# Attention probabilities and quantised activations transposed by DMA instead of TensorE, with one score row buffer and two pairs of attention banks

### What is the reference?

```python
def ln(x):  # layernorm over the last axis, eps 1e-5
    return (x - x.mean(-1)) / sqrt(x.var(-1) + 1e-5)

# x: 16 x 2048 x 1024 float32, WQ, WK, WV: 1024 x 1024
y = ln(x)
q, k, v = y @ WQ.T, y @ WK.T, y @ WV.T
scores = q @ k.T * 1024 ** -0.5              # causal
masked = where(tril(scores) == 0, -inf, scores)
x = x + ln(softmax(masked) @ v)
# feed-forward layer with int8 weights
z = ln(x)
z = z * rsqrt(mean(z ** 2) + 1e-6)
scale = 127 / clip(absmax(z), 1e-5)
zq = clip(round(z * scale), -128, 127) / scale
x = x + ln(zq @ (w_int8 * weight_scale).T + bias)
```

### What was edited?

The probabilities are made by halves of at most 8 blocks (1024 columns): exponential, high part and low part of a half, written side by side into one buffer per half (`pp`). SyncE issues one DMA transpose for each half (high and low blocks together) into one of three buffers `pt`, from which TensorE reads its weights; the transpose of the quantised rows is a DMA too, from `qn` straight into `qt`. TensorE's transposes and VectorE's copies out of PSUM are gone. The score row has one buffer where it had two, so the scores of the next tile are written after the low parts of this one are done. The two PSUM banks that held transposed blocks become a second pair for the product with the values (banks 6 and 7 on odd tiles). The order of the tiles, of VectorE's and ScalarE's work and of SyncE's queue is rearranged; output stores and residual loads stay in SyncE's queue, behind the transposes of a step.

```diff
-    tail = [nt // 2 - 3, nt // 2 - 2, nt // 2 - 1]
...
+    return [8, 15, 1, 14, 3, 13, 0, 12, 4, 11, 2, 10, 9, 5, 6, 7]
...
-        ph, pl = a2("ph", [128, 2048]), a2("pl", [128, 2048])
-        row = [a2(f"row{i}", [128, 2048], F32) for i in range(2)]
-        ptb = [a2(f"ptb{i}", [128, 2, 4, 128]) for i in range(2)]
+        pp = [a2(f"pp{i}", [128, 2048]) for i in range(2)]
+        row = a2("row", [128, 2048], F32)
+        pt = [a2(f"pt{i}", [128, 2048]) for i in range(3)]
...
+                    yield ("AV", s, i, 0), 6 if i % 2 else 2
+                    yield ("AV", s, i, 1), 7 if i % 2 else 3
...
+        def transpose_p(s, i):
+            for h, bs in enumerate(halves(i)):
+                u = half_no[s, i, h]
+                w = 128 * len(bs)
+                SY.wait_ge(v_pl, u + 1)
+                if u >= 3:
+                    wait_attended(SY, u - 3)
+                SY.dma_start_transpose(
+                    out=pt[u % 3][:, 0:2 * w].rearrange("p (b t) -> p b t", t=128),
+                    in_=pp[h][:, 0:2 * w]).then_inc(pt_in[u % 3], 16)
...
+        def transpose_q(s, i):
+            SY.wait_ge(v_q, s * NCH + i + 1)
+            if i:
+                wait_full(SY, "FF", s, i - 1, 1)
+            SY.dma_start_transpose(out=qt.rearrange("p (j t) -> p j t", j=EC),
+                                   in_=qn).then_inc(qt_in, 16)
...
+                if n_pieces(i + 1) > 1:
+                    if i:
+                        transpose_q(s, i - 1)
+                    transpose_p(s, i + 1)
+                else:
+                    if i + 1 < NCH:
+                        transpose_p(s, i + 1)
+                    if 0 < i <= NCH:
+                        transpose_q(s, i - 1)
                 if i >= 2:
                     t = s * NCH + i - 2
                     SY.wait_ge(g_o, t + 1)
                     ld(out_d[s, TAU[i - 2] * 128:(TAU[i - 2] + 1) * 128, :], xc[i % 2],
                        o_out[i % 2])
                     if i < NCH:
+                        SY.wait_ge(o_out[i % 2], 16 * (t // 2 + 1))
                         load_xr(s, i)
...
+                if i + 1 < NCH:
+                    score(s, i + 1)
...
                 if 0 <= i < NCH:
-                    last = len(blocks(i)) - 1
...
+                    for h in range(len(halves(i))):
+                        attend(s, i, h)
...
-        def exponent(s, i):
+        def probabilities(s, i):
...
+            for h, bs in enumerate(halves(i)):
+                u = half_no[s, i, h]
+                w = 128 * len(bs)
+                r = row[:, 1024 * h:1024 * h + w]
+                SC.activation(r, r, AF.Exp, bias=col(b + 4),
+                              accum_out=col(b + (5, 26)[h])).then_inc(a_exp, 1)
+                SC.wait_ge(a_exp, u + 1)
...
+                    wait_pt(SC, pp_before[u])
+                SC.copy(pp[h][:, 0:w], r).then_inc(a_ph, 1)
...
-            if i >= 2 and k == 0:
-                V.wait_ge(a_ph, s * NCH + i - 1)
-                V.wait_ge(v_pl, s * NCH + i - 1)
+            if k == 0 and half_no[s, i, 0]:
+                V.wait_ge(v_pl, half_no[s, i, 0])
...
-        def pt_out(s, i, p):
...
-        def qt_out(s, i):
```

More of the change, by code:

```diff
@@ L21, in tile_order @@
 def tile_order(nt):
-    tail = [nt // 2 - 3, nt // 2 - 2, nt // 2 - 1]
[L25 to L31, removed]
+    assert nt == 16
+    return [8, 15, 1, 14, 3, 13, 0, 12, 4, 11, 2, 10, 9, 5, 6, 7]
 def build_nc(NSEQ, S):
@@ L55, in build_nc @@
     T, V, SC, G, SY = nc.tensor, nc.vector, nc.scalar, nc.gpsimd, nc.sync
-    PS = [nc.alloc_psum_tensor(f"ps{i}", [128, 512], F32).ap() for i in range(6)]
-    TP = [nc.alloc_psum_tensor(f"tp{i}", [128, E], BF16).ap() for i in range(2)]
-    HP = PS + [tp.bitcast(F32) for tp in TP]
+    PS = [nc.alloc_psum_tensor(f"ps{i}", [128, 512], F32).ap() for i in range(8)]
     full = [nc.alloc_semaphore(f"full{i}") for i in range(8)]
@@ L164, in build_nc @@
     hk_in = [nc.alloc_semaphore(f"hk_in{i}") for i in range(4)]
+    qt_in = nc.alloc_semaphore("qt_in")
+    pt_in = [nc.alloc_semaphore(f"pt_in{i}") for i in range(3)]
+    p_half = nc.alloc_semaphore("p_half")
     lt_in = [nc.alloc_semaphore(f"lt_in{i}") for i in range(2)]
@@ L197, in pieces, with halves @@
         return [min(512, nk - k) for k in range(0, nk, 512)]
-    def blocks(i):
+    def halves(i):
         nb = TAU[i] + 1
-        return [list(range(b, min(b + 4, nb))) for b in range(0, nb, 4)]
+        return [list(range(b, min(b + 8, nb))) for b in range(0, nb, 8)]
+    half_no, half_of, pp_before, pp_last, pp_end = {}, [], {}, [None, None], {}
+    for s in range(NSEQ):
+        for i in range(NCH):
+            for h in range(len(halves(i))):
+                u = len(half_of)
+                half_no[s, i, h] = u
+                half_of.append((s, i, h))
+                pp_before[u], pp_last[h] = pp_last[h], u
+        pp_end[s] = tuple(pp_last)
     def n_pieces(i):
         return len(pieces(i)) if i < NCH else 0
-    def ff_late(i):
-        return 0 <= i < NCH - 2 and n_pieces(i + 3) < 2
     NORM_AT = {7: 0, 9: 1, 11: 2, 13: 3}
@@ L231, in fills @@
             for i in range(-1, NCH + 1):
-                K = n_pieces(i + 1)
-                for k in range(K - 1):
+                for k in range(n_pieces(i + 1)):
                     yield ("SC", s, i + 1, k), 0
-                if K == 1:
-                    yield ("SC", s, i + 1, 0), 0
                 if 0 <= i < NCH:
[L238 to L248, removed]
+                    yield ("AV", s, i, 0), 6 if i % 2 else 2
+                    yield ("AV", s, i, 1), 7 if i % 2 else 3
+                if nxt and i == NCH:
+                    yield ("KG", s + 1, 0, 2), 0
                 if i >= 1:
-                    yield ("QT", s, i - 1), 6
-                    if nxt and i == NCH:
-                        yield ("KG", s + 1, 0, 2), 0
                     yield ("FF", s, i - 1, 0), 4
-                if i >= 1 and not ff_late(i - 1):
                     yield ("FF", s, i - 1, 1), 5
@@ L260, in build_nc @@
     bank, before = {}, {}
-    count, last = [0] * 8, {"kg": 1, "tp": 1}
+    count, last = [0] * 8, {"kg": 1}
     for key, b in fills():
         if key[0] == "H":
-            b = key[1] if key[1] < 8 else (key[1] - 8) % 6
+            b = key[1] % 8
         elif key[0] == "V":
@@ L269, in build_nc @@
             b = last["kg"]
-        elif b == 6:
-            last["tp"] ^= 1
-            b = 6 + last["tp"]
         bank[key], before[key] = b, count[b]
@@ L317, in wait_ln_read, with wait_pt, wait_attended, u_first @@
             wait_lt(eng, s, g - 1, 3)
+    def wait_pt(eng, u):
+        eng.wait_ge(pt_in[u % 3], 16 * (u // 3 + 1))
+    def wait_attended(eng, u):
+        s, i, h = half_of[u]
+        if h + 1 == len(halves(i)):
+            wait_full(eng, "AV", s, i, 1)
+        else:
+            eng.wait_ge(p_half, u_first(u))
+    def u_first(u):
+        return sum(h + 1 < len(halves(i)) for _, i, h in half_of[:u + 1])
     def sync():
@@ L514, in sync @@
                 ld((dd, yy)[j % 2].bitcast(I32), wf_d[j * 128:(j + 1) * 128, :], wf_ld[j % 2])
+                if j == 3:
+                    transpose_p(s, 0)
             for i in range(NCH + 2):
-                if 2 <= i + 2 < NCH:
+                nxt = s + 1 < NSEQ
+                if i + 2 < NCH:
                     load_q(s, i + 2)
[L518 to L540, removed]
+                if nxt and NCH - 4 <= i < NCH:
+                    load_h_up(i - NCH + 4)
+                if nxt and i == NCH - 3:
+                    load_x(s + 1, 0, 0)
+                    load_x(s + 1, 0, 1)
+                if nxt and i == NCH - 2:
+                    transpose(s + 1, 0, 1)
+                    load_x(s + 1, 0, 3)
+                if nxt and i == NCH - 1:
+                    spill(s + 1, 0, 0)
+                    spill(s + 1, 0, 1)
+                    transpose(s + 1, 0, 3)
+                    spill(s + 1, 0, 2)
+                if n_pieces(i + 1) > 1:
+                    if i:
+                        transpose_q(s, i - 1)
+                    transpose_p(s, i + 1)
+                else:
+                    if i + 1 < NCH:
+                        transpose_p(s, i + 1)
+                    if 0 < i <= NCH:
+                        transpose_q(s, i - 1)
                 if i >= 2:
@@ L546, in sync @@
                     if i < NCH:
+                        SY.wait_ge(o_out[i % 2], 16 * (t // 2 + 1))
                         load_xr(s, i)
-        for b in range(2):
-            SY.wait_ge(o_out[b], 16 * NSEQ * NCH // 2)
+                if nxt and i == NCH - 3:
+                    transpose(s + 1, 0, 0)
+                    load_x(s + 1, 0, 2)
+                if nxt and i == NCH - 2:
+                    transpose(s + 1, 0, 2)
+                if nxt and i == NCH - 1:
+                    load_x(s + 1, 1, 0)
+                    load_x(s + 1, 1, 1)
+                    spill(s + 1, 0, 3)
     def pool():
```

(214 more changed lines are left out.)

### What does the profiler show before the change?

How to read it: one execution, slowest core, us unless ns; L and a number is a source line. 1 busy time by engine, 2 the same in 40 slices (tenths; PEclk the granted TensorE clock), 3 DMA queues, 4 the chain that set the end, 5 groups by cost and what they waited for, 6 DMA issues and landing times.

```text
span 1753.0 us, 23191 instructions; the slowest of 8 cores (1742.7 to 1753.0 us)
## 1 busy us (share of the span) xinstructions
PE 1634.8 (93%) x8220; PEld 780.7 (45%) x8352; DVE 775.0 (44%) x1558; ACT 366.0 (21%) x649; POOL 101.7 (6%) x61
## 2 busy tenths in 40 slices
PE   7989999999998999999759999999999899999983
PEld 3434444444444444455323444444444444454531
DVE  4432222211255666656664222221134566675674
ACT  4433132211102111121322222221110221112111
POOL 0000000000101010010121000000010110101011
PEclk9999999999999999999888999999999999999996
DMA  8598565723302111213352646561430211112111
GB/s 247 139 275 222 162 186 161 182 96 120 121 13 73 36 62 47 73 68 112 98 142 89 167 125 174 168 180 64 143 107 1 73 40 69 54 56 73 37 49 48
DMA packets 125297, 190.79 MB, mean 109 GB/s; under 512 B 72832, under 2 KB 72832, under 8 KB 125184
## 3 DMA queue, kind: packets, MB, share of 16 engines
q1 hardware_dynamic: 125184, 189.30, 35.9%
HBM read 130.55 MB, written 41.94 MB: 98 GB/s over the span
## 4 chain that ended last, share of the span: by engine, by line
PE 79%; DVE 7%; DMA 5%; issue 4%; ACT 3%; POOL 1%; DVEq 0%; ACTq 0%; SPq 0%; POOLq 0%
PE ps L626 6%; PE ps L643 6%; PE ps L627 6%; PE ps L628 6%; PE ps L644 6%; PE ps L642 6%; PE ps L692 5%; PE ps L662 5%; PE ps L693 5%; PE ps L661 5%; PE ps L660 5%; PE ps L691 5%; PE ps L712 4%; DMA xc<-x 2%; POOL xc L583 1%
## 5 line engine op out<-in xcount | busy, mean ns | idle before, releaser
L692 PE MATMUL ps<-vl,ptb 128*128 128x512 bf16 x530 | 205.0, 387 | 18.9 <-DVE ptb L1018 17.7
L662 PE MATMUL ps<-kgh,qb 128*128 128x512 bf16 (+3 forms) x634 | 216.9, 347 | 0.6
L661 PE MATMUL ps<-kgl,qb 128*128 128x512 bf16 (+3 forms) x628 | 214.7, 346 | 0.7
L660 PE MATMUL ps<-kgh,qb 128*128 128x512 bf16 (+3 forms) x626 | 213.9, 346 | 0.3
L691 PE MATMUL ps<-vh,ptb 128*128 128x512 bf16 x516 | 200.0, 388 | 14.4 <-DVE ptb L1018 14.1
L693 PE MATMUL ps<-vh,ptb 128*128 128x512 bf16 x538 | 208.0, 387 | 0.7
L643 PE MATMUL ps<-wvs,lt 128*128 128x512 bf16 x441 | 167.1, 379 | 0.7
L644 PE MATMUL ps<-wvs,lt 128*128 128x512 bf16 x441 | 167.1, 379 | 0.4
L642 PE MATMUL ps<-wvs,lt 128*128 128x512 bf16 x434 | 164.5, 379 | 0.4
L967 DVE TENSOR_TENSOR kgl<-ps,kgh 128x512 bf16<-128x512 f32 x64 | 44.3, 692 | 250.9 <-ACT kgh L818 250.9
L712 PE MATMUL ps<-wfb,qt 128*128 128x512 bf16 x499 | 122.9, 396 | 18.9 <-DVE qt L1084 16.0
(11 more groups left out here) (129 smaller groups left out, 2169.2 us busy)
## 6 DMA issues: line engine op xcount, KB each, us to landing
wvs<-wv_s SPq DMA_DIRECT2D x128, 256.0 KB, 3.0
hs<-h_s SPq DMA_DIRECT2D x40, 512.0 KB, 3.6
qb<-q_s SPq DMA_DIRECT2D x32, 512.0 KB, 4.5
xc<-x SPq DMA_DIRECT2D x32, 512.0 KB, 3.7
out<-xc SPq DMA_DIRECT2D x32, 512.0 KB, 2.6
xin<-x SPq DMA_DIRECT2D x28, 512.0 KB, 5.3
q_s<-lt SPq DMA_DIRECT2D x28, 512.0 KB, 3.8
wst<-wq SPq DMA_DIRECT2D x8, 512.0 KB, 5.1
```

Source lines behind the costliest of these rows:

```text
L660: T.matmul(ps[:, 0:w], q[:, 0, j], kgh[:, r], start=(j == 0), stop=False)
L661: T.matmul(ps[:, 0:w], q[:, 0, j], kgl[:, r], start=False, stop=False)
L662: t = T.matmul(ps[:, 0:w], q[:, 1, j], kgh[:, r], start=False, stop=(j == EC - 1 and k + 1 < len(ws)))
L692: T.matmul(ps, pb[:, 0, m], vl[:, o], start=False, stop=False)
```

### How fast was the old version?

| | |
|---|---|
| device time, median of 3 | 1755.96 us (1751.69 the fastest) |
| the profiled execution's own time | 1754.81 us |
| span of its slowest core | 1753.0 us (all cores: 1742.7 to 1753.0) |
| TensorE busy / VectorE / ScalarE / GpSimd | 1634.8 / 775.0 / 366.0 / 101.7 us |
| mean granted TensorE clock, that core | 0.973 |
| TensorE transposes | 272 high and 272 low blocks of probabilities, 256 blocks of quantised rows |
| copies of transposed blocks by VectorE | 80 of probabilities, 32 of quantised rows |

### What was expected?

TensorE was taken to bound the attention tiles; 1756 us less 44 us of transposes, less 25 us of waits, plus 8 us at the ends of sequences gave 1695 us, range 1650 to 1742 us.

### What happened to the run time?

New time over old: 0.9974, so close to no change.

The kernel with the change takes 1747.68 us (median of 12 runs), the one before 1752.66 us (12 runs): a ratio of 0.9974, 95% interval 0.9962 to 0.9986. It is faster by 0.3%, not by the 3.5% that was forecast, and outside the range.

What follows compares the result with a forecast made beforehand.

Steps and rivals of the forecast that it cites:

- The transposes: TensorE, attention tiles: 800 transposes of 55 ns each leave the path, 44 us less.
- The probabilities in time: DMA transposes of probabilities, 10 us estimated from last score to first transposed half, mostly covered by 10 to 20 us of TensorE's work.
- Half of the 50 us of reachable waits come back: TensorE's waits for copies and quantised rows: some 50 us within the change's reach, of which 25 us come back.
- the forecast's two terms for waits: TensorE's waits: 25 us of some 50 us come back, 8 us are lost at the two ends of sequences.
- The way to the other side: SyncE's order: store and residual load behind transposes, quantised rows 5 to 8 us late at most tile pairs; 1765 us.
- No gain to speak of: Whole kernel: time within 2% of the kernel before, chance 0.21.
- The ends of the sequences, 8 us lost: Two ends of sequences: a transfer stands in the open in place of 0.44 us and a copy, 8 us lost.

### Why the prediction of 1695 us missed

The forecast was 1756 us, less 44 us for TensorE's transposes, less half of the 50 us of waits that VectorE's copies and the single pair of banks had caused, and 8 us more for the ends of the sequences. Measured: 1747.7 us, against 1752.7 us before.

**The main cause: the change puts the store of an output, and with it the load of the next residual, behind the DMA transposes of the next tile's probabilities in SyncE's program order.** In one tile of the trace of after, the store was issued 6.5 us after the output was ready. VectorE then stood still for 8.58 us until the residual was there, the quantised rows behind it in VectorE's program were late, and TensorE stood before the feed-forward product: 93.3 us on core 6 in 14 waits, against 17.5 us for the rows and 16.0 us for their copies before. With the store and the load issued ahead of the probabilities' transposes, wherever the next tile has more than 512 columns, and nothing else changed, the kernel took 1689.1 us in place of 1747.7 us, and that wait was 28.3 us. The 58.6 us are more than the 52.7 us by which the forecast missed. From the residual sum to the quantised rows VectorE took 13.6 us in that tile with either order, so its own new order did not make them late.

On core 6 this order took 44.7 us off TensorE's waits and 63.6 us off the span, and the mean granted clock rose from 0.964 to 0.979. A wait can cost more than itself: behind one of 6.94 us the feed-forward product's 16 matmuls took 5.56 us at a granted clock of 0.64, behind one of 1.75 us 3.6 us at 1.00. How much of the remaining 18.9 us this makes up, no run separates.

Where the waits lie shows how far the cause reaches. These are all of TensorE's waits on core 6 in the attention tiles, in us, added up from the timelines and split where the residual sum of a sequence's thirteenth tile starts:

| kernel | until then, both sequences (first twelve tiles) | from then on (last four tiles) |
|---|---|---|
| before | 24.6 | 47.5 |
| after | 50.6 | 59.2 |
| after, the store ahead in SyncE's queue | 11.1 | 56.0 |
| after, the store in GpSimd's queue | 17.2 | 70.8 |

The late store holds the first twelve tiles. In the last four TensorE's waits stay above those of before with either order.

**The transposes: right.** 800 transposes at 55 ns are 44 us, and core 6's time outside TensorE's waits fell by 42 us. The Trainium skill, "TensorE: Matmul & The Clock Gate", section "Wait — 56ns, not 53.3ns?", has 55.6 ns from start to start for 128 columns and 215.7 ns for 512 at the higher clock; the trace of before agrees with 55 ns and 0.216 us.

**The probabilities in time: right.** A DMA transpose of a half landed in 4.2 us in the median, and TensorE waited 4.0 us for the probabilities in all, where it had waited 31.8 us for their copies. Once the store stands ahead, the two claims meet in SyncE's queue, and this wait is 38.5 us: the order decides who waits, and the late store cost more here, since VectorE stops with it. Of the 38.5 us, 29.3 us are three waits in the last four tiles of the sequences.

**Half of the 50 us of reachable waits come back: this step failed.** It counted the waits that leave and took the waits for quantised rows to shrink with VectorE's copies. They grew by 60 us: 38 us in 8 waits in the first twelve tiles, where before had none, since there the rows themselves come late, and 22 us in the last four. In the tile described under the main cause half of TensorE's wait was the lateness of the rows and half their transfer, which stands in the open once the rows are late. When TensorE made these transposes again, earlier in its order, it waited 85.6 us for VectorE's quantised rows with no transfer in their path, and the kernel took 1779.7 us. Of the 50 us, moreover, some 30 us lay in the last four tiles, where neither order of the store made the waits less.

With the store ahead TensorE's waits came to 83.0 us, 16.9 us under those of before, and the forecast's two terms for waits, 25 us back and 8 us lost, come to 17 us. In part that is luck: 9.0 us of it are one wait of before, for a DMA transpose in the preparation of the second sequence, that no term of the sum named.

**The way to the other side was named, and then not weighed.** The forecast said in a sentence that the store and the residual load would stand behind the transposes, that VectorE would stop, and that 5 to 8 us at most pairs of tiles would give about 1765 us. The mechanism is the one that was found, with less loss by 17 us: in the first twelve tiles TensorE waited 8 times for quantised rows, 4.8 us on average. The figure of 1765 us had taken the low end, 14 times 5 us; 14 times 8 us are 112 us, or 1807 us, a loss of over 2%. No gain to speak of had been given a chance of 0.21. Two things could have raised it. In the trace of before VectorE already waited for residuals, 43.1 us in all, with the store issued within 0.1 us of the output; 8.5 us of that are 7 waits in the first twelve tiles, so the residual came there with little to spare. And the program shows where a delay enters: SyncE reaches the store only after the second half's low part is written. The kernel before, with nothing but the wait for the next tile's low part put ahead of its store, took 1800.0 us against 1754.5 us, and VectorE's wait for residuals was 110.2 us; so that place in the order can cost 45 us without these transposes.

**A term that the sum lacked.** TensorE waited 12.4 us for a score bank that VectorE had not emptied. With the store ahead, and still a single row buffer, this wait is gone, so it belongs to the same cause, and not to the buffer.

**The ends of the sequences, 8 us lost: about right.** In the last four tiles of both sequences TensorE's waits went from 47.5 to 59.2 us, 12 us more, and with the store ahead to 56.0 us, 8.5 us more. The last wait for quantised rows went from 12.8 to 16.3 us with either order of the store. The two waits of 13 us at the end of the first sequence were 2.9 us each with the store ahead, but two waits of 9 us for transposed probabilities came in their place.

A queue of its own for the store and the load, GpSimd's, gave 1728.7 us. It took the waits of the first twelve tiles from 50.6 to 17.2 us, as it should if the late store held them, but those of the last four rose to 70.8 us, and this queue costs more for each transfer. The Trainium skill, "DMA: Bandwidth & Descriptors", section "Specifications", has about 1 us to the first byte of a transfer issued by GpSimd and about 0.6 us for one issued by SyncE; the traces agree in direction, with 3.2 us to the landing of a store and 4.7 us to that of a residual load on GpSimd's queue, in the median, and 2.6 and 4.1 us on SyncE's with the store ahead. Why the last four tiles waited longer stays open.

### What carries over to other kernels?

Before work is moved to transfers, write down the program order of the queue that issues them, with the semaphore that each waits for, and ask of every transfer behind a new wait who stands still until it lands. A wait that already stands in the trace (here VectorE's for the residual) has no slack: a delay ahead of it makes it longer, and the engine that bounds the kernel pays a part of it (here VectorE waited 113 us more for residuals with the late store than with the store ahead, and the kernel took 59 us more). Ask also in which tiles a wait lies before it is counted as one that comes back: 47.5 of the 72 us that TensorE waited in the attention tiles before lay in the last four tiles of the sequences, and stayed. When the strongest objection to a forecast can be put in microseconds from rows, put it into the sum and not beside it.

### What did the runs show of the hardware that was not expected?

The issue of a DMA transpose holds SyncE for 1.23 us in the median for the quantised rows, and that of a plain transfer for 0.33 us; two transposes of probabilities in a row held it for 3.7 to 5.5 us together with what they waited for (3.7 to 4.0 us in the kernel with the change, up to 5.5 us with the store ahead), and the store behind them was held for 0.5 to 1.0 us in place of 0.34 us.
